# Graph and attention kernel: last edge layer's rows added block by block, two layernorms in one, V and Q weights in the gather buffer's memory, memsets in the first gather loop

### Which function is being tuned?

```python
def layernorm(x):                      # the outer one, no gain or bias
    mu, var = mean(x), mean((x - mu) ** 2)       # over the 512 columns
    return (x - mu) * rsqrt(var + 1e-5)

def gine_layer(x, src, dst, w, eps, We, be, W1, b1, gamma, beta, W2, b2):   # 4 of these
    m = relu(x[src] + w @ We + be)               # 41250 edges x 512
    h = ((1 + eps) * x + segment_sum(m, dst)) @ W1 + b1
    h = relu(batchnorm_over_nodes(h) * gamma + beta)
    return relu(h @ W2 + b2)

x = x + gine_layers(layernorm(x))                # x: 1250 x 512 f32
# attention and mixture block, on layernorm(x):
hx = layernorm(layernorm(x)) * ln_g + ln_b       # one outer, one of the block itself
q, k, v = hx @ Wq, hx @ Wk, hx @ Wv              # 8 heads of 64, q and k l2-normed, times gains
x = x + mixture(attention(q, k, v) @ Wo)
x = x + graph_mean(layernorm(x))                 # also needs pair counts (src, dst)
x = x + nibble_pipeline(layernorm(x))
```

### What does the change do?

Three things. First, in the last edge layer each block of 125 rows is, as soon as its product with W2 is there, given its bias by VectorE, then passed through relu and added to `x` by one VectorE instruction, and its statistics are taken; when a column group's four blocks are in (groups 0 and 1), `twice_normed` gives both layernorms with one pass over the rows: the variance of the rows after the first is var / (var + eps), so both together are one factor, 1 / sqrt(var (1 + eps) + eps^2). ScalarE and VectorE no longer do `relu`, `start_sums` and `to_table` after the last layer. `ln_g` and `ln_b` become scale and bias per partition of ScalarE's copy out of the transposes. Second, `gathered_rows` gets memory that outlives the edge layers, and Wv and Wq are loaded into it once the last layer's sums are done; Wk alone is loaded when `project_qkv` begins. Third, the memsets of `sums_of_pairs` become nine (eight of one block, one of two) and move from the first layer's statistics to its gather loop, one after each of the nine groups of one tile that stand in the loop after every 16 groups.

```diff
+def twice_normed(k, vec, chain, root_ready, root_done, turn, ci, told):
+
+
+    b0, nb = COLS[ci]
+    span = slice(b0, b0 + nb)
+    for b in range(b0, b0 + nb):
+        chain.mark(vec.bn_aggr(k.mv2[:, b, :], k.stats2[:, b, :]))
+    chain.wait()
+    chain.step(vec.tensor_scalar(k.rstd2[:, span], k.mv2[:, span, 1], 1.0 + LN_EPS, LN_EPS * LN_EPS,
+                                 ALU.mult, ALU.add))
+    vec.sem_inc(root_ready, 1)
+    vec.wait_ge(root_done, turn)
+    chain.step(vec.reciprocal(k.rstd2[:, span], k.rstd2[:, span]))
+    for b in range(b0, b0 + nb):
+        vec.tensor_scalar(k.xn[:, b, :], k.x[:, b, :], k.mv2[:, b, 0:1], k.rstd2[:, b:b + 1],
+                          ALU.subtract, ALU.mult).then_inc(told, 1)
...
+        CLEARED = [slice(i, i + 1) for i in range(NB - 2)] + [slice(NB - 2, NB)]
...
+                sp.wait_ge(agg_done, L)
+                for i, name in enumerate(("L0_ffn_Wv", "L0_ffn_Wq")):
+                    sp.dma_start(k.wv_wq[:, i], weights(a[name])).then_inc(k.wv_wq_loaded, 16)
...
+                        if first and g >= LAG and GROUP_AT[g - LAG] >= G0:
+                            vec.memset(sums_of_pairs[:, CLEARED[GROUP_AT[g - LAG] - G0], :], 0).then_inc(sums_cleared, 1)
...
                             vec.bn_stats(stats[:, m, ci, :], hT[:, m, b0 * NP:(b0 + nb) * NP]).then_inc(vsteps, 1)
-                            if first and ci < 2:
-                                of = slice((ci * KC + m) * NB // 8, (ci * KC + m + 1) * NB // 8)
-                                vec.memset(sums_of_pairs[:, of, :], 0).then_inc(sums_cleared, 1)
...
+                    if l == L - 1:
+                        return
                     for b in range(NB):
                         vec.wait_ge(mm2, l * NB + b + 1)
                         vec.tensor_tensor(k.xn[:, b, :], mm_ps[b % 4][0:NP, :], b2[0:NP, :], ALU.add
...
-                vec.tensor_tensor(k.x[:], k.x[:], k.xn[:], ALU.add).then_inc(vsteps, 1)
-                vec.wait_ge(vsteps, 3 + L * (NTR + KC + 5))
+                vec.wait_ge(vsteps, 2 + L * (NTR + KC + 5))
+                ln = Chain(vec, ln_steps)
+                for b in range(NB):
+                    vec.wait_ge(mm2, (L - 1) * NB + b + 1)
+                    vec.tensor_tensor(k.xn[:, b, :], mm_ps[b % 4][0:NP, :], b2[0:NP, :], ALU.add).then_inc(added2, 1)
+                    vec.wait_ge(added2, (L - 1) * NB + b + 1)
+                    ln.step(vec.scalar_tensor_tensor(k.x[:, b, :], k.xn[:, b, :], 0.0, k.x[:, b, :], ALU.max, ALU.add))
+                    ln.mark(vec.bn_stats(k.stats2[:, b, :], k.x[:, b, :]))
+                    for ci in range(2):
+                        if b + 1 == COLS[ci + 1][0]:
+                            ln.wait()
+                            twice_normed(k, vec, ln, ln_root, ln_rooted, ci + 1, ci, hx_ready)
+                ln.wait()
+                vec.wait_ge(hx_ready, COLS[2][0])
...
+                    if l == L - 1:
+                        for ci in range(2):
+                            b0, nb = COLS[ci]
+                            act.wait_ge(ln_root, ci + 1)
+                            act.activation(k.rstd2[:, b0:b0 + nb], k.rstd2[:, b0:b0 + nb], ACT.Sqrt).then_inc(ln_rooted, 1)
+                        return
...
-                            pe.wait_ge(sums_cleared, 8)
+                            pe.wait_ge(sums_cleared, NB - 1)
...
-        hx = k.sbuf("hx", [NP, NB, D], F32, c)
+        hx = k.xn
         hxT = k.sbuf("hxT", [P, KC, N], F32, c)
-        w = k.sbuf("qkv_w", [P, 3, KC, D], F32, c)
-        ln_g = k.sbuf("ln_g", [P, D], F32, c)
-        ln_b = k.sbuf("ln_b", [P, D], F32, c)
+        wk = k.sbuf("wk", [P, KC, D], F32, c)
+        w = [k.wv_wq[:, 1], wk[:], k.wv_wq[:, 0]]
...
-                sp.dma_start(ln_g[:], bcast(a["L0_ffn_ln_g"], D)).then_inc(ln_loaded, 16)
-                sp.dma_start(ln_b[:], bcast(a["L0_ffn_ln_b"], D)).then_inc(ln_loaded, 16)
+                sp.dma_start(wk[:], weights(a["L0_ffn_Wk"])).then_inc(wk_loaded, 16)
...
-                for n, name in enumerate(("L0_ffn_Wq", "L0_ffn_Wk", "L0_ffn_Wv")):
-                    sp.dma_start(w[:, n], weights(a[name])).then_inc(w_loaded, 16)
...
-                for ci, (b0, nb) in enumerate(COLS):
-                    blocks = range(b0, b0 + nb)
-                    norm_rows(vec, ch, root_ready, root_done, k.x, k.xn, stats, mv, rstd, 2 * ci + 1, blocks)
-                    norm_rows(vec, ch, root_ready, root_done, k.xn, hx, stats, mv, rstd, 2 * ci + 2, blocks)
-                    if ci == 0:
-                        vec.wait_ge(ln_loaded, 96)
-
-                        ch.mark(vec.tensor_scalar(gains[:, 0:1], gains[:, 0:1], float(DH) ** 0.5, None, ALU.mult))
-                    for b in blocks:
-                        ch.mark(vec.tensor_tensor(hx[:, b, :], hx[:, b, :], ln_g[0:NP, :], ALU.mult))
-                    ch.wait()
-                    for b in blocks:
-                        vec.tensor_tensor(hx[:, b, :], hx[:, b, :], ln_b[0:NP, :], ALU.add).then_inc(hx_ready, 1)
+                twice_normed(k, vec, ch, root_ready, root_done, 1, 2, hx_ready)
+                vec.wait_ge(gains_loaded, 64)
+                vec.tensor_scalar(gains[:, 0:1], gains[:, 0:1], float(DH) ** 0.5, None, ALU.mult).then_inc(gains_set, 1)
...
-                        act.activation(hxT[:, kc, b0 * NP:(b0 + nb) * NP], tr_ps[kc % 2][:, 0:nb * NP], ACT.Copy
+                        act.activation(hxT[:, kc, b0 * NP:(b0 + nb) * NP], tr_ps[kc % 2][:, 0:nb * NP], ACT.Identity,
+                                       bias=k.ln_cols[:, 1, kc:kc + 1], scale=k.ln_cols[:, 0, kc:kc + 1]
...
-                    pe.wait_ge(hx_ready, b0 + nb)
+                    if ci == 2:
+                        pe.wait_ge(hx_ready, nb)
...
-                        pe.wait_ge(w_loaded, 48)
+                        pe.wait_ge(k.wv_wq_loaded, 32)
...
+                    if n == NB:
+                        pe.wait_ge(wk_loaded, 16)
...
+        right = ExitStack()
+        k.rowsb = right.enter_context(nc.sbuf_tensor("gathered_rows", [P, SLOTS, D], F32, side="right"))
+        k.wv_wq = k.rowsb[:].rearrange("p s n -> p (s n)")[:, 0:2 * KC * D].rearrange("p (i c n) -> p i c n", i=2, c=KC)
...
+            right.close()
```

More of the change, by code:

```diff
@@ L46 @@
 FIX_EVERY = 16
+SLOTS = 11
 def group_order():
@@ L605, in gine_layers @@
     nc, a = k.nc, k.a
-    SLOTS = 11
     LAG = 2
@@ L635, in gine_layers @@
         cols = k.sbuf("gine_cols", [P, 4, KC], F32, c)
-        rowsb = k.sbuf("gathered_rows", [P, SLOTS, D], F32, c)
+        rowsb = k.rowsb
         hot = k.sbuf("one_hot_dst", [P, SLOTS, P], F32, c)
@@ L687, in gine_layers @@
         mm2, added2, x_new = S("mm2"), S("added2"), S("x_new")
+        ln_steps, ln_root, ln_rooted, hx_ready = S("ln_steps"), S("ln_root"), S("ln_rooted"), S("hx_begun")
         vsteps, stats_in, gathering = S("gine_vsteps"), S("stats_in"), S("gathering")
@@ L703, in _ @@
                 sp.dma_start(we[:], a["L0_gnn_We"][0, :, :].broadcast_to([P, D])).then_inc(we_loaded, 16)
+                for n, name in enumerate(("L0_ffn_ln_g", "L0_ffn_ln_b")):
+                    sp.dma_start(k.ln_cols[:, n, :], a[name].rearrange("(c p) -> p c", p=P),
+                                 allow_slow_non_contiguous=True).then_inc(k.ln_loaded, 16)
                 for l in range(L):
@@ L1165, in project_qkv @@
     with ExitStack() as c:
-        hx = k.sbuf("hx", [NP, NB, D], F32, c)
+        hx = k.xn
         hxT = k.sbuf("hxT", [P, KC, N], F32, c)
-        w = k.sbuf("qkv_w", [P, 3, KC, D], F32, c)
-        ln_g = k.sbuf("ln_g", [P, D], F32, c)
-        ln_b = k.sbuf("ln_b", [P, D], F32, c)
+        wk = k.sbuf("wk", [P, KC, D], F32, c)
+        w = [k.wv_wq[:, 1], wk[:], k.wv_wq[:, 0]]
         gains = k.sbuf("qk_gains", [P, 2], F32, c)
-        stats = k.sbuf("stats2", [NP, NB, 6], F32, c)
-        mv = k.sbuf("mv2", [NP, NB, 2], F32, c)
-        rstd = k.sbuf("rstd2", [NP, NB], F32, c)
         square = k.sbuf("square", [NP, 2, D], F32, c)
@@ L1180, in project_qkv @@
         S = lambda name: k.sem(name, c)
-        ln_loaded, w_loaded = S("ln_loaded"), S("qkv_loaded")
+        gains_loaded, wk_loaded, gains_set = S("qk_gains_loaded"), S("wk_loaded"), S("qk_gains_set")
         root_ready, root_done, steps = S("root_ready2"), S("root_done2"), S("steps2")
@@ L1196, in _ @@
                         sp.dma_start(gains[DH * half:DH * half + DH, n:n + 1],
-                                     a[name].rearrange("(p a) -> p a", a=1)).then_inc(ln_loaded, 16)
-                for n, name in enumerate(("L0_ffn_Wq", "L0_ffn_Wk", "L0_ffn_Wv")):
-                    sp.dma_start(w[:, n], weights(a[name])).then_inc(w_loaded, 16)
+                                     a[name].rearrange("(p a) -> p a", a=1)).then_inc(gains_loaded, 16)
             @block.gpsimd
@@ L1246, in _, with root @@
             def _(act):
[L1247 to L1251, removed]
+                def root():
```

(21 more changed lines are left out.)

### What did one profiled run look like?

One profiled execution on the slowest core, in us unless ns is written; L12 is line 12 of the kernel. 1 busy time (PEld: TensorE's weight loads), 2 busy tenths in 40 slices (PEclk: granted clock), 3 DMA queues, 4 the chain that ended last, 5 costly groups with the idle time before them and its releaser, 6 DMA issues. The chain is left out here.

```text
span 3239.6 us, 35006 instructions
## 1 busy us (share of the span) xinstructions
PE 2861.2 (88%) x7927; PEld 1224.0 (38%) x7927; DVE 2066.7 (64%) x3308; ACT 1814.5 (56%) x4821; POOL 1377.9 (43%) x1512
## 2 busy tenths in 40 slices
PE   3998887789998789998889989869999999998998
PEld 1323233233334333333433333434344464444433
DVE  7888874788995489888388899463555514113142
ACT  4666643899994799997489999332222220111001
POOL 5777750677772377775077777100111102001010
PEclk9999998999999899999999999989899888999995
DMA  6777750777772477775177777210100010100000
GB/s 200 210 211 211 210 164 23 225 202 211 205 204 78 161 201 211 205 205 166 37 231 211 204 205 211 86 46 1 29 17 16 16 67 13 39 26 29 6 22 10
DMA packets 150183, 406.98 MB, mean 126 GB/s; under 512 B 37335, under 2 KB 45994, under 8 KB 149679
## 3 DMA queue, kind: packets, MB, share of 16 engines
q0 software_dynamic: 106432, 348.28, 37.3%
q1 hardware_dynamic: 42210, 53.84, 5.3%
q10 hardware_dynamic: 1338, 2.62, 0.2%
HBM read 383.27 MB, written 16.75 MB: 123 GB/s over the span
## 5 line engine op out<-in xcount | busy, mean ns | idle before, releaser
L742 POOL DMA_INDIRECT gathered_rows<-node_table,src_i x1328 | 1257.4, 947 | 736.5 <-DMA node_table<-xe 303.9
L1009 PE MATMUL sum_ps<-gathered_rows,one_hot_dst 128*128 128x512 f32 x2656 | 1299.4, 607 | 94.6 <-DVE gathered_rows L771 35.8
L771 DVE SCALAR_TENSOR_TENSOR gathered_rows<-we_ps,weight_neg,gathered_rows 128x512 f32<-128x512 f32 x1328 | 947.7, 746 | 162.6 <-DMA gathered_rows<-node_table,src_i 101.8
L1009 PEld LDWEIGHTS sum_ps<-gathered_rows,one_hot_dst 128*128 128x128 f32 x2656 | 468.7, 190 | 585.3 <-issue 510.5
L784 DVE TENSOR_TENSOR agg<-sum_ps,agg 125x512 f32 x684 | 468.3, 685 | 76.6 <-PEq L1012 70.6
L917 ACT ACTIVATE hT<-iota_src_odd,pair_src_neg 128x1251 bf16<-128x1251 int16 x360 | 478.4, 1329 | 67.9 <-PE mm_ps L1118 67.6
L932 ACT ACTIVATE dst_distance<-iota_dst,dst_neg 128x128 f32<-128x128 f32 x1328 | 512.7, 386 | 0.0
L941 ACT ACTIVATE one_hot_dst<-dst_distance 128x128 f32<-128x128 f32 x1328 | 394.4, 297 | 141.1 <-PE sum_ps L1009 135.4
L1118 PE MATMUL mm_ps<-hT 128*128 128x417 bf16 x1080 | 251.3, 341 | 84.0 <-DVE sums_of_pairs L796 27.9
L1118 PEld LDWEIGHTS mm_ps<-hT 128*128 128x128 bf16 x1080 | 80.9, 97 | 403.7 <-issue 182.0
L1556 ACT ACTIVATE probT<-t_ps 125x250 f32<-125x250 f32 (+3 forms) x176 | 76.0, 432 | 184.6 <-PE t_ps L1497 184.4
(11 more groups left out here) (326 smaller groups left out, 2450.4 us busy)
## 6 DMA issues: line engine op xcount, KB each, us to landing
gathered_rows<-node_table,src_i POOLq DMA_INDIRECT x1328, 3.7
node_table<-xe SPq DMA_DIRECT2D x40, 256.0 KB, 2.0
gine_w<-in_L_gnn_W SPq DMA_DIRECT2D x8, 1024.0 KB, 13.8
moe_w<-in_L_ffn_W SPq DMA_DIRECT2D x16, 512.0 KB, 4.8
pair_sums<-sums_of_pairs SPq DMA_DIRECT2D x1, 3127.5 KB, 8.8
pair_sums_in<-pair_sums SPq DMA_DIRECT2D x1, 3127.5 KB, 11.4
q_and_peak<-qT SPq DMA_DIRECT2D x8, 312.5 KB, 3.3
k_and_one<-kT SPq DMA_DIRECT2D x8, 312.5 KB, 4.4
```

Source lines behind the costliest of these rows:

```text
L742: gp.indirect_dma_start(out=rowsb[:, s, :], out_offset=None, in_=k.node_table[:, :], in_offset=bass.IndirectOffsetOnAxis(ap=k.src_i[:, COL ...
L771: vec.scalar_tensor_tensor(rowsb[:, s, :], we_ps[:], k.weight_neg[:, COLUMN[t]:COLUMN[t] + 1], rowsb[:, s, :], ALU.mult, ALU.max).then_inc ...
L1009: pe.matmul(sum_ps[g % BANKS][:], hot[:, s, :], rowsb[:, s, :], start=(t == FIRST[g]), stop=(t + 1 == END[g])).then_inc(slot_free, 1)
```

### How fast was the old version?

| | |
|---|---|
| time, median of 3 runs (lowest to highest) | 3240.15 us (3236.02 to 3242.65) |
| the profiled execution's own time | 3241.73 us |
| its span in the profile | 3239.6 us |
| mean granted TensorE clock | 0.958 of full speed |
| TensorE (PE) busy | 2861.2 us, 88% |
| VectorE (DVE) busy | 2066.7 us, 64% |
| ScalarE (ACT) busy | 1814.5 us, 56% |
| GpSimd (POOL) busy | 1377.9 us, 43% |
| four edge layers and their dense parts | up to about 2141 us of the span |

### What happened to the run time?

The edit saved 1.0% of the run time.

The changed kernel takes 3208.3 us (median of 4 runs, 3201.64 to 3209.53) against 3240.9 us before. The ratio is 0.9895, with a 95% interval of 0.988 to 0.9909, so 29 to 39 us less. The forecast was 3205 us, range 3197 to 3219.

The account below looks back on a forecast made before the run. TensorE was taken as the engine the work waits for, idle twice for VectorE. Savings of 21.1 + 3.5 + 10.6 + 2.9 less 2.6 gave 35.5 us, so 3205 us, range 3197 to 3219.

Parts of the forecast that it names:

- The idle time at the handover: Last W2 product to attention block: TensorE's 25.48 us wait shrinks, back at about 2136.7 us, saving 21.1 us.
- a backlog from the second group's norm: Handover: that norm, about 3.3 us, leaves VectorE a small backlog, ending at 2135.2 us, before the barrier's 1.41 us.
- What of it carried the gain: Last edge layer: first eight blocks normed while W2's products run, about 2.1 us of VectorE per block, products every 3.4.
- The clock at the handover: After the handover: 32 products took 16.59 us, later 14.00, transposes slow too; shorter idle time gives 3.5 us back.
- The memsets' delay of the statistics: First layer's dense part: without memsets statistics end near 519.1 instead of 529.70 us, cutting TensorE's 15.46 us wait; 10.6 saved.
- The clock in the first layer: After the first layer's wait: 20 products took 11.69 us where 8.8 would do; some 2.9 us saved.
- The memsets' cost in the gather loop: First gather loop: nine memsets, about 10.9 us, mostly absorbed with 11 slots; 2.6 us charged.
- The argument that VectorE has 50 us to spare: Gather loop: VectorE waited 50.1 us of 300 for gathered rows, so the moved memsets are mostly absorbed.
- The other side, slower gather loops through the moved buffer: Gather loops, 2000 us: memsets and moved buffer slow them 2% or more, 40 us lost, 3245 us; slower 0.01.

### Why was the prediction right, and which of its terms were not?

The change made the kernel faster by 32.6 us (3240.9 to 3208.3), against 35.5 forecast. The main cause is a wait of TensorE's: between the last product of the fourth edge layer and the first transpose of the attention block it stood idle for 25.48 us while VectorE added rows and did two layernorms, gain and bias, and now it stands idle for 3.93 us. Up to the end of the second column group's products with Wv that saves 22.0 us. The second cause is the same kind of wait in the first layer, 15.46 us, now 4.80, where memsets had delayed the column statistics. With the memsets left where they were, the kernel took 3214.7 us, 19 to 32 us less than before; with nothing but the memsets moved it took 3230.0 us, 6 to 14 us less. The two waits are separate, each cut in the trace of one kernel without the other.

- **The idle time at the handover: right.** The forecast took 21.1 us, from VectorE's passes of 0.7 us per block, a backlog from the second group's norm, and the barrier. Measured 21.55 (25.48 - 3.93). VectorE ended 2.48 us after the last product, forecast 2.8.
- **What of it carried the gain.** The forecast told of additions, statistics and norms that run while W2's products do. With the norms alone put back behind the barrier and everything else changed, only 3.1 us of the 22.5 saved up to the end of the first 32 products with Wv were lost again, and 19.3 us stayed. By the durations in the trace of before, 8.0 us of these are VectorE's addition of ten blocks (5.49) and the first norm's statistics (2.47), which now run beside the products too, and 10.7 us are work that is gone: the second norm (5.6) and the passes with gain and bias (5.1). So overlap and dropped work gave about as much each; that is an estimate, since no run separates them. The early load of Wv and Wq holds 4.1 us: with the load issued in the new block, TensorE waited 4.52 us for it, while before VectorE's work had covered the load.
- **The clock at the handover: mis-sized.** The forecast gave 3.5 us for products and transposes that would come at full clock after a short wait. The first 32 products took 15.69 us, against 16.59 before and 14.00 at full clock. Even that 0.9 us isn't shown to be the change's: in the kernel with nothing but the memsets moved, TensorE waited 25.47 us at the old handover and the same products took 15.67. ScalarE's copies out of the transposes, now with scale and bias per partition, take 0.76 us in the median where plain ones took 0.59, and in the second column group the transposes and copies ahead of the products take 0.5 us longer (3.67 against 3.14); over the whole handover, to the end of the second group's products, 22.0 us are saved (31.7 up to there, of which 9.7 were saved before the handover), 0.4 beyond the idle time. The clock was full when TensorE came back at 2126.6 us, was at half from 2128, and was full again at 2135. With 20 extra transposes to fill the wait, idle time 1.80 us, it fell all the same and the products took 15.89 us. With the norms put back behind the barrier and 8.42 us of waiting, the half clock was over at 2136 us, before the products began at 2137.04, and they took 14.00: the longer wait lost less to the clock than the shorter one. The step that failed was "with 4 us of idle time I expect 3.5 us of that back": the shorter wait didn't remove the stretch at half clock, and the products ran into its last 3.4 us (2130.92 to 2134.4). The Trainium skill, page "TensorE: Matmul & The Clock Gate", section "What's actually happening", has two levels, 1.2 and 2.4 GHz, and lets the engine's recent activity choose between them; the rows agree in the levels (0.50 and 1.00 of full speed), and that the level follows the activity with a delay is what the stretches at 2128 and 2135 us show.
- **The memsets' delay of the statistics: right.** 10.6 us forecast, 10.66 measured (15.46 - 4.80).
- **The clock in the first layer: wrong.** The forecast gave 2.9 us. The wait was short now, but W2's products still began at half clock, with 4.80 us of waiting as with 15.46; only the time until it rose differed, about 3 us in the changed kernel's profile and 5 in that of the memsets moved alone. In the changed kernel's profile the 80 products took 36.10 us against 37.44 before; in the profiles of five other kernels with the short wait they took 36.27 to 37.46. At most part of 1.3 us is the change's. The trace of before had shown it: in the last layer the same 80 products came after 4.80 us of waiting, began at half clock and took 35.95 us, 1.5 less than after the first layer's 15.46 us, and not 2.9.
- **The memsets' cost in the gather loop: over-sized.** 2.6 us charged, 0.7 in the trace, and none that can be shown: with no memset in the loop, in the kernel with the memsets put back between the first layer's statistics, the last 32 products with W1 began at 512.11 us, later than the 511.77 of the changed kernel. VectorE's wait for gathered rows fell by 10.1 us for 11.0 us of memsets. The argument that VectorE has 50 us to spare held for single memsets of 1.1 us, 41 us apart. With four memsets in a row the stage ended 18.9 us later, though their 42 us were below that sum; the loop fell behind only after the bursts, and half of it, 9.7 us, after the last and longest one (10.3 us).
- **The other side, slower gather loops through the moved buffer: not seen.** From the end of W2's products in the first layer to their end in the last it is 1561.4 us before and 1563.05 with only the memsets moved, both with the buffer where it was; with the buffer moved it is 1563.0 after and 1563.4 to 1565.7 in five more kernels. A cost of 1 to 3 us is thus not excluded, one of 40 is.

The sum, term by term: 35.5 forecast, less 4.7 (6.4 booked for the clock, 0.4 and at most 1.3 found), plus 1.9 (the memset charge), plus 0.5 (the handover's idle time), less 1.6 (layers two to four, longer in this trace), is 31.6, and the traces have 31.7 up to the end of the second column group's products with Wv. The two waits, 31.7 us of the 35.5, were forecast by the right mechanism and to the right size; that the total came within 3 us is in part luck, since the clock's gain was booked 4.7 us too high and the memsets' cost 1.9 us too high, and the two cancel in part. The trace pair's 39.8 us would flatter the forecast: 8 us of it lie behind the changed places, in stages whose length differs from one execution to the next by as much.

### What carries over to other kernels?

Read a stage boundary as the idle time of the engine that matters, and ask for each instruction in the other engine's chain whether it can be dropped, spread by block over the stage before, or folded into a copy that is made anyway; here work that was dropped gave about as much as work that now overlaps. Small work may ride for nothing in a loop that another engine paces, but in short pieces (1.1 us here; 5.4 us already cost time): the sum of an engine's waits isn't the room for a burst. Don't book a clock gain for shortening a wait unless a stretch of the trace with the same short wait shows the full clock after it; the 4.8 us waits of the later layers' products, with half clock after them, were there to be looked at.

### What did the runs show of the hardware?

- The granted clock of TensorE fell only some us after the engine paused, and in the changed kernel when it had resumed already. There the last product ended at 2122.66 us, the first transpose began at 2126.59, and the stretches read:

```profile
2124.00:2126.00 2.00, 0.00 (x0) 0.00 (x0) 1.11 (x2) 0.00 (x0) 0.00 (x0) 1.00 0.00 0
...
2128.00:2129.00 1.00, 0.87 (x4) 0.88 (x5) 0.80 (x1) 0.73 (x2) 0.78 (x1) 0.50 0.69 213
...
2135.00:2136.00 1.00, 1.00 (x4) 0.42 (x3) 0.00 (x0) 0.00 (x0) 0.00 (x0) 1.00 0.06 16
```

  Full clock (2.4 GHz) while TensorE is idle and at its first eight transposes (1.04 us), half (1.2 GHz) at the next eight (1.93 us), and full again in the midst of the products. Before, with the last product ended at 2132.38 us, it was at half from about 2137, with TensorE still idle.
- ScalarE's copy out of the transposes takes 0.17 us longer with scale and bias given per partition: 0.762 us in the median, where the plain copy took 0.587 (the function went from Copy to Identity with it). The Trainium skill, page "ScalarE: Activation LUTs", section "What ACT_TABLE_LOAD costs", puts such an operand at about 93 ns each; two of them, 0.19 us, agree with the trace.
- A small `tensor_scalar` of VectorE's stood still until a `memset` of GpSimd's was over. Behind the barrier it took 1.94 us in the changed kernel and 1.73 in the kernel with the norms put back behind it, where the next ones took 0.17; GpSimd's `memset` of 2.24 us ended at 2128.79 and 2129.75 us, the `tensor_scalar` at 2128.81 and 2129.78, and so within 0.03 us in all six profiles with the new code. Before, it began at 2144.46, after the `memset`'s end at 2143.74, and took 0.17. No run moves the `memset`, so the cause is read from these times alone.
- The same code of the attention stage takes 279 to 293 us from one profiled execution to another, with stretches at 0.76 to 0.82 of the full clock in the profile of before (292.7 us): differences of some us between two traces must be located before they are put down to a change.
